# Adding a convolution's bias on GpSimd instead of on TensorE

**Profiler page.** The page is one execution under the profiler, slowest core; times in us unless marked ns, Lnnn a source line. Parts: engine busy times, 40 slices in busy tenths (PEclk is TensorE's granted clock), DMA queues, the critical chain, the costliest instruction groups (busy, mean ns, idle before and its releaser), DMA issues.

```text
span 1477.4 us, 20572 instructions; the slowest of 8 cores (1465.9 to 1477.4 us)
## 1 busy us (share of the span) xinstructions
PE 1334.5 (90%) x6370; PEld 612.6 (41%) x6496; DVE 1074.2 (73%) x1272; ACT 682.3 (46%) x1010; POOL 528.5 (36%) x466
## 2 busy tenths in 40 slices
PE   2899999898999998986766699999999998899998
PEld 1344444443444443332322244444444455344443
DVE  4389898998999972895599998999899877011111
ACT  4567877575888766764423332354225422300000
POOL 3224343555433442455166533443343423100000
PEclk9899999999999999999889899999999999999999
DMA  9697989788543467587674552725534258894991
GB/s 285 209 240 202 254 224 244 214 223 230 159 127 101 118 222 169 162 219 240 221 175 127 136 122 100 150 64 115 137 115 102 71 137 162 180 196 117 187 195 71
DMA packets 273866, 248.38 MB, mean 168 GB/s; under 512 B 224848, under 2 KB 224864, under 8 KB 273760
## 3 DMA queue, kind: packets, MB, share of 16 engines
q1 hardware_dynamic: 235200, 115.92, 37.0%
q0 software_dynamic: 30928, 108.05, 22.2%
q10 hardware_dynamic: 7632, 23.10, 5.0%
HBM read 129.56 MB, written 64.49 MB: 131 GB/s over the span
## 4 chain that ended last, share of the span: by engine, by line
PE 47%; DVE 21%; issue 14%; DMA 10%; ACT 4%; POOL 3%; DVEq 1%; SPq 0%; ACTq 0%; POOLq 0%
PE ps L1474 16%; PE ps L1521 10%; PE ps L1503 7%; PE ps L1492 6%; DVE val L1020 5%; DVE scl L1005 4%; DVE bnb L971 3%; PE ps L1321 3%; PE ps L1354 2%; DVE scl L1008 2%; DVE inv L1011 2%; DMA val<-w_gate 2%; PE ps L1396 2%; DMA xo<-x_all 2%; DMA val<-w_up 2%
## 5 line engine op out<-in xcount | busy, mean ns | idle before, releaser
L1321 PE MATMUL ps<-w,xT 128*128 128x512 bf16 x1997 | 457.9, 384 | 35.0 <-ACT vext L773 9.6
L1189 POOL TENSOR_TENSOR out<-val,scl 128x1024 bf16<-128x1024 f32 x126 | 246.9, 1959 | 499.1 <-DVE val L1023 498.8
L1474 PE MATMUL ps<-rg,xqT 128*128 128x512 bf16 (+1 forms) x1509 | 314.8, 367 | 28.3 <-DVE val L1130 26.6
L1321 PEld LDWEIGHTS ps<-w,xT 128*128 128x128 bf16 x2048 | 198.9, 99 | 268.2 <-issue 49.5
L1474 PEld LDWEIGHTS ps<-rg,xqT 128*128 128x128 bf16 x1536 | 150.7, 99 | 188.0 <-issue 40.3
L1013 DVE TENSOR_TENSOR val<-val,inv 128x1024 f32<-128x1024 f32 x126 | 198.0, 1571 | 13.8 <-DVE inv L1011 0.9
L797 ACT ACTIVATE mag<-val 128x1024 f32<-128x1024 f32 x126 | 132.2, 1051 | 119.7 <-DVE val L1013 118.4
L1023 DVE SCALAR_TENSOR_TENSOR val<-mag,val 128x1024 f32<-128x1024 f32 x126 | 162.6, 1290 | 13.4 <-DVE val L1020 0.5
L1020 DVE SCALAR_TENSOR_TENSOR val<-mag,val 128x1024 f32<-128x1024 f32 x126 | 164.7, 1307 | 7.8 <-ACT mag L797 7.7
L1005 DVE TENSOR_REDUCE scl<-val 128x64 f32<-128x1024 f32 x126 | 152.1, 1207 | 15.2 <-DMA val<-w_gate 6.7
L1521 PE MATMUL ps<-wd,hqT 128*128 128x512 bf16 x689 | 151.5, 379 | 1.8 <-DVE yo L1144 1.0
(11 more groups left out here) (93 smaller groups left out, 1225.2 us busy)
## 6 DMA issues: line engine op xcount, KB each, us to landing
xb<-x_all SPq DMA_DIRECT2D x64, 512.0 KB, 5.7
cst<-conv_wT SPq DMA_DIRECT2D x32, 512.0 KB, 6.7
val<-w_gate POOLq DMA_DIRECT2D x22, 512.0 KB, 5.9
val<-w_up POOLq DMA_DIRECT2D x22, 512.0 KB, 6.4
val<-w_down POOLq DMA_DIRECT2D x22, 512.0 KB, 4.7
hqd<-out POOLq DMA_DIRECT2D x44, 256.0 KB, 2.6
xo<-x_all SPq DMA_DIRECT2D x16, 512.0 KB, 5.5
oad<-xo POOLq DMA_DIRECT2D x16, 512.0 KB, 3.4
```

The source lines that it names most:

```text
L1189: engine.tensor_tensor(blk(out[sl][:]), blk(val[sl][:]), scl[sl][:].unsqueeze(2).broadcast_to([128, 64, QB]), ALU.mult).then_inc(G_out, 1)
L1321: mm = engine.matmul(bank[:], xt[:, kc, i * 128:(i + 1) * 128], wq_[part, kc][:, hh * 512:(hh + 1) * 512], start=kc == 0, stop=kc == 7)
L1474: mm = engine.matmul(bank[:, 0:w], xqT[kc][:, t * 128:(t + 1) * 128], ring[occ % 2][m][kc][:, 0:w], start=kc == 0, stop=kc == 7)
```

**Timings so far.**

| | us |
|---|---|
| median of three executions | 1483.01 |
| profiled execution | 1479.0 |
| its span, slowest core (all cores 1465.9 to 1477.4) | 1477.4 |
| TensorE matmuls busy | 1334.5 (90%) |
| VectorE busy | 1074.2 (73%) |
| ScalarE busy | 682.3 (46%) |
| GpSimd busy | 528.5 (36%) |
| first and last `conv2` matmul start at | 871.8 and 1319.5 |

**Reference program.**

```python
xn = layernorm(x)
return x + attn_block(xn) + fp4_ffn(xn)

def attn_block(x):                       # C = 1024, 16 heads
    q, k, v = split(rmsnorm(x) @ qkv_w.T)
    q, k = exp(-q*q/2), exp(-k*k/2)
    out = q @ (k.T @ v) / (q @ k.sum())  # per head
    x = x + gamma * (out @ proj_w.T + proj_b)
    h = gelu(rmsnorm(x) @ conv1_w.T + conv1_b)        # 2048 wide
    return x + gamma * (h @ conv2_w.T + conv2_b)      # conv2_b: the bias

def fp4_ffn(x):                          # each operand quantized in blocks of 16
    h = silu(q4(x) @ q4(w_gate).T) * (q4(x) @ q4(w_up).T)   # 2816 wide
    return q4(h) @ q4(w_down).T
```

**Patch.** The scaled bias is kept on all 128 partitions, and GpSimd adds it to each loaded `oat` tile at the start of the `conv2` beat, ahead of that beat's store and load. VectorE waits for that add instead of for the load. The one-row matmuls are gone; the sixteenth matmul of a half closes its sum.

```diff
-    gc2b = lin('gc2b', [1, C], BF16)
+    gc2b = lin('gc2b', [128, C], BF16)
...
-                    ve.wait_ge(L_oat[a % 2], 16 * (a // 2 + 1))
+                    ve.wait_ge(G_b, a + 1)
                     engine.tensor_tensor(oat[a % 2][:, cs], B[6 + hh][:], oat[a % 2][:, cs],
                                          ALU.add).then_inc(V_oa, 1)
...
+        def oat_bias(t):
+            gp.wait_ge(L_oat[t % 2], 16 * (t // 2 + 1))
+            engine.tensor_tensor(oat[t % 2][:], oat[t % 2][:], gc2b[:], ALU.add
+                                 ).then_inc(G_b, 1)
...
+        engine.dma_start(rowt[:], d_c2b.partition_broadcast(128)).then_inc(L_row, 16)
+        gp.wait_ge(L_row, 32)
+        engine.tensor_tensor(gc2b[:], rowt[:], gam[:], ALU.mult).then_inc(G_row, 1)
...
-            elif kind == 'conv2' and a >= 1:
-                oat_store(a - 1)
-                if a + 1 < T_own:
-                    oat_load(a + 1)
+            elif kind == 'conv2':
+                oat_bias(a)
+                if a >= 1:
+                    oat_store(a - 1)
+                    if a + 1 < T_own:
+                        oat_load(a + 1)
...
-                        engine.matmul(B[6 + hh][:], hdT[m][:, i * 128:(i + 1) * 128],
-                                      c2[m][:, hh * 512:(hh + 1) * 512], start=m == 0,
-                                      stop=False)
-                    engine.matmul(B[6 + hh][:], ones1[:], gc2b[:, hh * 512:(hh + 1) * 512],
-                                  start=False, stop=True).then_inc(P_c2, 1)
+                        mm = engine.matmul(B[6 + hh][:], hdT[m][:, i * 128:(i + 1) * 128],
+                                           c2[m][:, hh * 512:(hh + 1) * 512], start=m == 0,
+                                           stop=m == 15)
+                    mm.then_inc(P_c2, 1)
```

More of the change, by code:

```diff
@@ L340, in build_nc @@
     G_n = sem('g_n')
+    G_b = sem('g_b')
     G_xo = sem('g_xo')
@@ L424, in build_nc @@
                A0 + (156 * KB + 2080 * i if i < 2 else 20 * KB)) for i in range(3)]
-    rowt = at('rowt', [1, C], F32, A0 + 40 * KB)
+    rowt = at('rowt', [128, C], F32, A0 + 40 * KB)
     ident = at('ident', [128, 128], BF16, A0 + 44 * KB)
@@ L1280, in gpsimd_program @@
         engine.dma_start(gam[:], d_gamma.partition_broadcast(128)).then_inc(L_const[4], 16)
[L1281 to L1287, removed]
+        engine.dma_start(rowt[0:1, :], d_pb[:]).then_inc(L_row, 16)
+        gp.wait_ge(L_row, 16)
+        gp.wait_ge(L_const[4], 16)
+        engine.tensor_tensor(gpb[:], rowt[0:1, :], gam[0:1, :], ALU.mult).then_inc(G_row, 1)
+        gp.wait_ge(G_row, 1)
+        engine.dma_start(rowt[:], d_c2b.partition_broadcast(128)).then_inc(L_row, 16)
+        gp.wait_ge(L_row, 32)
+        engine.tensor_tensor(gc2b[:], rowt[:], gam[:], ALU.mult).then_inc(G_row, 1)
         for b, (kind, a) in enumerate(beats):
```

**Forecast.** The prediction took TensorE as the bound, VectorE close behind and becoming the limit. Waits of about 34 us, less run-ahead and 22 us idle, were said to leave about 12 us over the 13 us gain: 1495 us, 1479 to 1511.

**Effect.** The kernel now needs 2.6% more time.

The changed kernel took 1520.42 us (median of four, 1518.82 to 1528.15) against 1481.66 us for the kernel before (median of four, with one more execution than above): a ratio of 1.0257, 95% interval 1.0219 to 1.0294. It is slower by about 39 us.

What follows compares the result with a forecast made beforehand.

Steps and rivals of the forecast that it cites:

- the wait: At six of the first eight conv2 tiles VectorE waits some 5.6 us for GpSimd's bias add, about 34 us.
- The gain: In the second convolution, 32 one-row matmuls at 0.40 us of TensorE time go away: 13 us, as a ceiling.
- The step that failed: From 860 to 1100 us, TensorE's run-ahead and VectorE's idle time were to take in part of about 34 us of waits.
- VectorE's 22 us idle: VectorE's idle time from 860 to 1100 us, 22 us, set against about 34 us of waits for the bias add.
- the three pairs of banks: TensorE's run-ahead of VectorE, expected to hide part of some 12 us lost; no separate size given.
- The sum: Over the whole kernel, waits less what run-ahead and idle time take in exceed the matmul saving by about 12 us.
- the last group: Tile 14's bias add waits for a late load and holds up tile 13's store; 3 us of gain goes there.

**Why the prediction was right about the wait and wrong about its price.**

**The main cause.** The kernel is slower because VectorE, which feeds TensorE in the units, was made to wait for an add that stands in GpSimd's program behind the output multiply which VectorE itself has just released. Tile by tile VectorE idled 5.7 us (10 us at two of the last tiles, 67.8 us in all on the slowest core), and TensorE, which cannot start a pair of banks that VectorE has not emptied, idled 38.9 us in the units in place of 6.1 us. The loss lies in the three stretches of TensorE's stream where `conv2` tiles stand between units. This is VectorE's account of these three together, in us, mean of the cores; "waits" are those above 0.15 us, and the rest, some 14 us in each kernel, is smaller gaps and waits for loads:

| kernel | length | VectorE busy | waits for the bias add | waits for TensorE |
|---|---|---|---|---|
| before | 234.0 | 197.3 | | 22.3 |
| changed, with the adds left out | 224.6 | 198.2 | | 12.1 |
| changed, the same adds with nobody waiting | 239.3 | 215.6 | | 10.2 |
| changed, the wait kept, the add cut to 16 of 1024 columns | 248.1 | 190.4 | 31.2 | 12.1 |
| changed | 268.5 | 195.4 | 47.1 | 12.2 |

Against the kernel without the adds the changed one is 43.9 us longer here, and VectorE waits 47.1 us for the add while its busy time does not rise. From the first `conv2` matmul to the last stage, a part that took 445.4 us before, it took 479.5 us and the one without the adds 434.5 us: the adds cost 45 us. With the wait kept and the add cut to almost nothing it took 456.9 us, so half of the 45 us is the place alone.

**The gain was sized right.** The prediction had 32 one-row matmuls at 0.40 us, 13 us: with them gone and no add, that part fell by 10.9 us. It was not enough to matter, and over half of it is invisible while TensorE waits: putting the matmuls back into the changed kernel cost 3.9 us where 24 of them stand, not 10.

**The wait was sized right.** Forecast were 5.6 us a tile at six of the first eight tiles, 34 us; the trace has 5.7 to 6.0 us at six of them and 2.1 us at a seventh, 36.5 us in all.

**The step that failed is what was to take the wait in.** The prediction set VectorE's 22 us idle from 860 to 1100 us against it, and the three pairs of banks that TensorE runs ahead. Neither absorbed much: the two conv2 stretches where those tiles lie took 16.9 and 15.8 us more than in the kernel without adds, 32.7 us for 35.7 us of waits (mean of the cores). The reason is in the trace of before. VectorE's waits for TensorE from 860 to 1100 us, the idle time that a later VectorE can use up, were the first two of these lines:

```profile
DVE val L1130 <- PE ps L1474: 3.8, 2, 1.9
DVE oat L1137 <- PE ps L1506: 2.8, 2, 2.2
DVE val L1023 <- DVE val L1020: 0.5, 1, 0.5
```

That is 6.6 us, not 22; nearly all the rest is gaps under 0.15 us between operations that follow one another. And the gain itself uses up those 6.6 us: with the one-row matmuls gone and no add, VectorE's waits for TensorE in these two stretches were 0.7 us in all (mean of the cores), so no idle time was left to set against the wait. Idle time also helps only where it lies: the conv1 stretches between, at 78.9 and 71.7 us, neither lost nor gave back anything. The banks that TensorE has ahead can delay a stall, but VectorE made up little of its lag within a stretch, and the rest reached TensorE all the same.

**The sum does not follow from its own terms.** Of 34 us of waits less 22 us idle, 12 us are left; of the 13 us of gain, 10 are left after the 3 that the last group was to lose. That makes 2 us of loss, not "12 us over the gain". The waits in the third group of tiles, two of 5.7 us, were not priced either. So it is in part luck that the forecast pointed to a loss. By the runs the sum for the three stretches is 47.1 us of waits, less 9.4 us of gain, less some 3 us taken in: 34.5 us.

**The clock fell, but this is no cost beside the wait.** Behind a wait of 5.77 us TensorE ran at the lower of its two clock levels, 1.2 in place of 2.4 GHz, 0.45 us a matmul; in the next tile it was back:

```profile
888.92:892.49 3.57, 3.57 (x8) 1.28 (x10) 3.15 (x5) 0.00 (x0) 2.09 (x2) 0.50 0.10 34
895.00:901.80 6.80, 6.80 (x33) 3.03 (x32) 6.28 (x9) 1.06 (x1) 3.07 (x3) 1.00 0.29 78
```

In the three stretches TensorE was busy 229.4 us with the matmuls for which it took 217.2 us without the adds. But in the first two of them VectorE never waited for TensorE (no wait above 0.15 us on any core), so the slower matmuls only filled time in which TensorE would have waited; in the third VectorE waited 12.2 us for it in place of 11.4.

**What stands in the way of a repair: the engines exclude each other.** In the changed kernel this cost nothing that shows, since VectorE stands idle while the add runs. Where nobody waits, a GpSimd add of 2.14 us stretched VectorE's two-operand multiply from 1.23 to 3.30 us, VectorE's busy time in the three stretches rose by 17.4 us, and the part took 14.2 us more than without adds. Moving the add one beat ahead therefore got back 24 of the 45 us and left the kernel 1.1% slower than before (ratio 1.011, 1.0036 to 1.0184). The Trainium skill (SBUF — State Buffer, "SBUF: two separate sides") says that of a VectorE operation with two SBUF inputs and a GpSimd operation "the other fully blocks"; the multiply, ending 1.09 us after the add, agrees. The trace of before already showed it beside GpSimd's output multiply of 901.53 to 903.46 us: a VectorE operation with two operands in SBUF, 1.22 us alone, took 2.05 us and ended 1.08 us after it.

```profile
902.49 2.05 DVE L1020 SCALAR_TENSOR_TENSOR val<-mag,val 128x1024 f32<-128x1024 f32 x1
```

**The last group came out near what was said.** The add of tile 14 waited 6.78 us for its load and held the store of tile 13; the last two stretches took 60.5 us in place of 60.8. But without the adds they took 59.2 us, so of the 3 us of gain forecast to go there, only 1.6 were to be had.

**Outside.** Some 4 us of the difference lie ahead of conv2. TensorE's wait for its input where the bias row now comes to 128 partitions grew only from 5.03 to 5.80 us; the rest was not traced.

**What to carry to other kernels.**

When work moves to an engine with idle time, look at where in that engine's program it will stand, and what stands ahead of it there that the waiting engine has itself just released: half of the loss here was that, with an add of almost no length. From an engine's idle time count only what is a wait for the engine it feeds, in the same stretch, and only what is left once the gain is taken: the TensorE time saved here was the time that VectorE had waited for. Where VectorE has operands in SBUF, count a GpSimd add for VectorE too: some 26 us of adds that nobody waited for made VectorE 17 us busier.

**What the runs showed of the hardware that was not expected.**

- A VectorE multiply of 128x1024 with both operands in SBUF took 3.30 us instead of 1.23 beside a GpSimd add of 2.14 us, and ended 1.09 us after it; VectorE's reduction of one operand kept its 1.21 us beside a GpSimd multiply.
- Not every operation of one tile is spared. In the kernel whose adds nobody waits for, VectorE's scaling of a 128x64 tile, 0.20 us alone, took 2.25 us beside GpSimd's output multiply and ended 0.06 us after it, though its record starts 0.25 us ahead:

```profile
911.88 2.25 DVE L1011 TENSOR_SCALAR scl<-scl 128x64 f32<-128x64 f32 x1
912.13 1.94 POOL L1192 TENSOR_TENSOR out<-val,scl 128x1024 bf16<-128x1024 f32 x1
```

- A one-row matmul costs TensorE 0.40 us of its stream where a full one costs 0.216 us. No weight load ran in the 0.42 us ahead of its own, for a reason that the profile does not show:

```profile
1292.63 0.09 PEld L1506 LDWEIGHTS ps<-gc2b,ones1sb 1*128 1x128 bf16 x1 [0.42 <-issue]
1292.63 0.39 PE L1506 MATMUL ps<-gc2b,ones1sb 1*128 1x512 bf16 x1
```

- A DMA of one 4 KB row issued by GpSimd kept it waiting 3.6 us on the mean of 14 waits of one core and 10.3 us at worst; the median from issue to landing was 2.8 us there.
